# A fused RWKV and mixture-of-experts layer on eight cores: norms by halves, a moved transpose, one bias product, paced weight loads, zeros as filler

## The chip, the cores and the metric

One Trainium2 chip, all eight NeuronCores, one program on each and no traffic between them. The metric is the device time in microseconds of the slowest core. The kernel is written by hand: each engine's instruction stream is written out in order, and semaphores are the only order between engines.

## The reference

```python
xn = _layernorm(x)                      # x: (4, 1024, 128)
x  = x + attn(xn) + moe(xn)

# attn: token-shift mixes of h = ln1(xn)
k, v, r = (h*tm + shift(h)*(1-tm)) @ att_{k,v,r}w.T   # three products
rwkv = sigmoid(r) * _wkv(time_decay, time_first, k, v) # a scan over all 1024 steps
y = xn + rwkv @ att_ow.T
h2 = ln2(y); xk, xr = mixes of h2 and shift(h2)
attn = y + sigmoid(xr @ f_rw.T) * (relu(xk @ f_kw.T)**2 @ f_vw.T)

# moe: 8 experts, hidden 512, two of them per token by softmax(x @ Wr.T)
for e in range(8):
    w_e = share of expert e for each token
    out += w_e * (gelu(x @ W1[e].T + b1[e]) @ W2[e].T + b2[e])
```

All data is float32. The input setup spreads the weights and biases, so no term can be dropped.

## The kernel before

Each core owns 512 consecutive tokens (TOK) of one of the four sequences, as NT = 4 tiles of 128 tokens; a second set of 512, the prefix, is the first half of the same sequence, from which a core recomputes the state that its scan starts with. The channel count is 128, so one product of 128 channels by 512 tokens fills one PSUM bank.

Experts. `up(e)` (line 208) does the four blocks of 128 hidden units of expert e; each block is a `split_mm` of three products of 512 columns (lines 199 to 201): both factors are split into a rounded part (`_hi`, type fp32r) and a rest (`_lo`). Three PSUM banks `H` are used in turn, so block i waits for the gelu of block i-3. ScalarE evaluates gelu out of PSUM (line 390). `down(e)` (line 217) multiplies with W2 in full float32, 16 products that each show as two matmuls, and VectorE adds the weighted result in `take_y(e)` (line 514). Before `up(e)`, W1 of expert e must be rounded by ScalarE (`round_w1`, line 380) and its rest taken by VectorE (`split_w1`, line 491).

Attention. VectorE and ScalarE form the normalised prefix and own tokens; the prefix is `zp_tok`, the own tokens `z_tok`. TensorE transposes them (`turn`, line 205), ScalarE applies the layer norm's scale and bias (`hp`, `hm`), VectorE mixes each token with the one before (`xkp`, `xk`, `xvp`, ...), TensorE multiplies (lines 280 to 298: k and v of the prefix and of the own tokens, then r), and VectorE and ScalarE run the scans. The result `rw` goes through `attention_out` (line 313), a second norm, and the channel mix (`gate_in`, `channel_in`, `channel_out`).

Start. SyncE's queue loads x_own, W1 of expert 0, the prefix and so on, with all expert weights queued without waits (lines 174 to 188). VectorE takes the moments of x_own (line 477, 480), ScalarE the roots, VectorE the reciprocals (line 525) and the normalised tiles `xn_tok` (line 528). TensorE transposes them (line 249), ScalarE rounds them to `x_hi` (line 401), VectorE takes `x_lo` (line 539). Until then TensorE runs `keep_busy` products of the tile `warm` (line 234), which holds ones.

Order of TensorE's stream, lines 253 to 371: nine products of the first three blocks, eight small ones for the router's logits (lines 267, 268), transpose of the own tokens, fourth block, transpose of the prefix, `up(1)`, k of the prefix (280), k of the own tokens (283), v of the prefix (285), `down(0)`, three blocks of `up(2)`, `down(1)`, v and r of the own tokens (293 to 298), the last block of `up(2)`, transpose of the token weights `w_tok` (303), `up(3)`, the bias products `w_tok` by `b2` (310), then from line 356: `down(2)`, `up(4)`, `down(3)`, `attention_out`, `up(5)`, `down(4)`, `up(6)`, `turn_h2`, `down(5)`, `up(7)` and the channel mix.

```python
            for n in range(NT):
                last = mm(tile(A[1], n), wT[:, n * P:(n + 1) * P], b2_sb[:], start=True, stop=True)
            last.then_inc(b2_ps, 1)
```

Of the kernel before, what the change touches and what calls it, by code (L numbers as in the profile page):

```python
# [28 lines left out]
G_BUFS = 3  # L29
PRE_N = TOK - 1  # L30
# [3 lines left out]
def build(nc, x_own, x_pre, small, kvr, mats, b2, w12, out):  # L34
# [3 lines left out]
    with ExitStack() as ctx:  # L38
# [29 lines left out]
        root, r = sb("root", [P, 2 * NT]), sb("r", [P, 2 * NT])  # L68
# [3 lines left out]
        neg_mean, shift = sb("neg_mean", [P, NT]), sb("shift", [P, NT])  # L72
# [8 lines left out]
        share2, share, w_tok = (sb(n, [P, NT, EXP]) for n in ("share2", "share", "w_tok"))  # L81
        wT = sb("wT", [EXP, TOK])
# [32 lines left out]
        def vec(col):  # L115
# [3 lines left out]
        x_own_in, x_pre_in, small_in, kvr_in = sem("x_own_in"), sem("x_pre_in"), sem("small_in"), sem("kvr_in")  # L119
# [9 lines left out]
        w1_rounded0, w1_rounded, w1_split = sem("w1_rounded0"), sem("w1_rounded"), sem("w1_split")  # L129
# [15 lines left out]
        logit_ps, logit_sb, gap_ready, ed_ready, w_ready, wT_ps, wT_sb, b2_ps, acc_ready = (  # L145
            sem(n) for n in ("logit_ps", "logit_sb", "gap_ready", "ed_ready", "w_ready", "wT_ps", "wT_sb", "b2_ps",
# [26 lines left out]
        def _(sp):  # L173
            sp.dma_start(x_tok[:], x_own).then_inc(x_own_in, 16)
# [20 lines left out]
        def _(pe):  # L195
# [12 lines left out]
            def up(e, ms=range(HC)):  # L208
                pe.wait_ge(w1_split, e + 1)
                for m in ms:  # L210
# [4 lines left out]
                    split_mm(H[i % 3][:], w1_hi[:, e, cols], w1_lo[:, e, cols], x_hi[:], x_lo[:]).then_inc(up_done, 1)  # L215
# [64 lines left out]
            mm(A[0][:], kvr_sb[:, 0, :], xkp[:], start=True, stop=True).then_inc(kp_ps, 1)  # L280

# [4 lines left out]
            down(0)  # L286
# [87 lines left out]
        def _(act):  # L374
            act.dma_start(small_sb[:], small).then_inc(small_in, 16)
            A_ = nc.scalar.activation

            def round_w1(e):
                act.wait_ge(w1_in[e], 16)
                A_(w1_hi[:, e], w_sb[:, e, 0, :], ACT.Copy).then_inc(w1_rounded, 1)  # L380
# [13 lines left out]
            act.wait_ge(own_stats, 1)  # L394
            A_(column(root[:, 0:NT]), mv[:, :, 1:2], ACT.Sqrt, bias=eps[:, 0:1])

            A_(column(root[:, NT:]), mv[:, :, 1:2], ACT.Sqrt, bias=eps_sq[:, 0:1], scale=1.0 + EPS).then_inc(roots_own, 1)
            nc.scalar.preload_act_table(ACT.Gelu)
            for i in range(2):
                act.wait_ge(xT_ps, i + 1)  # L400
                A_(x_hi[:, 2 * i * P:2 * (i + 1) * P], (A[0], Y[0])[i][:, 0:2 * P], ACT.Copy).then_inc(x_rounded, 1)
            act.wait_ge(shift_ready, 1)
            for n in range(NT):
                last = A_(z_tok[:, n, :], x_tok[:, n, :], ACT.Identity, bias=shift[:, n:n + 1],
                          scale=r[:, NT + n:NT + n + 1])
# [5 lines left out]
            gelu(0, range(3, HC))  # L411
            act.wait_ge(zmT_ps, 1)
            A_(hm[:, 1:], A[1][:], ACT.Identity, bias=vec(LN1_B), scale=vec(LN1_W)).then_inc(hm_ready, 1)
            gelu(1, range(0, 1))
# [3 lines left out]
            gelu(1, range(1, HC))  # L418
# [24 lines left out]
            A_(wT[:], A[0][0:EXP, :], ACT.Copy).then_inc(wT_sb, 1)  # L443
# [19 lines left out]
        def _(dve):  # L463
# [11 lines left out]
            def moments(src, bn_, mv_, n_tiles, signal=None):  # L475

                last = [step(V.bn_stats(bn_[:, n, :], src[:, n, :])) for n in range(n_tiles)]  # L477
                for n in range(n_tiles):
                    after(last[n])
                    u = V.bn_aggr(mv_[:, n, :], bn_[:, n, :])  # L480
                    if signal is not None and n == n_tiles - 1:
                        u.then_inc(signal, 1)
                        dve.wait_ge(signal, 1)
                    else:
                        u = step(u)
                if signal is None:
                    after(u)

            def split_w1(e):
                dve.wait_ge(w1_rounded, e)  # L490
                V.tensor_tensor(w1_lo[:, e], w_sb[:, e, 0, :], w1_hi[:, e].bitcast(f32), ALU.subtract)\  # L491
# [29 lines left out]
            dve.wait_ge(x_own_in, 16)  # L521
            moments(x_tok, bn, mv, NT, own_stats)
            neg = step(V.tensor_scalar(column(neg_mean[:]), mv[:, :, 0:1], -1.0, None, ALU.mult))
            dve.wait_ge(roots_own, 1)
            V.reciprocal(r[:], root[:]).then_inc(rstd_own, 1)
            dve.wait_ge(rstd_own, 1)
            for n in range(NT):
                V.tensor_scalar(xn_tok[:, n, :], x_tok[:, n, :], mv[:, n, 0:1], r[:, n:n + 1],  # L528
                                ALU.subtract, ALU.mult).then_inc(norm_x, 1)
            after(neg)  # L530
            V.tensor_tensor(shift[:], neg_mean[:], r[:, NT:], ALU.mult).then_inc(shift_ready, 1)
            dve.wait_ge(w1_in[0], 16)
            V.tensor_copy(w1_hi[:, 0], w_sb[:, 0, 0, :]).then_inc(w1_rounded0, 1)
            dve.wait_ge(w1_rounded0, 1)
            V.tensor_tensor(w1_lo[:, 0], w_sb[:, 0, 0, :], w1_hi[:, 0].bitcast(f32), ALU.subtract).then_inc(w1_split, 1)
            for i in range(2):
# [4 lines left out]
            dve.wait_ge(small_in, 16)  # L541
            dve.wait_ge(x_pre_in, 16)
# [66 lines left out]
            split_w1(3)  # L609
# [154 lines left out]
```

## Time and profile before

| | us |
|---|---|
| time, median of three runs | 92.53 |
| time, lowest and highest of the three | 84.07, 93.28 |
| the profiled execution: its time | 82.43 |
| the profiled execution: span of the slowest core, 5 | 80.6 |
| the profiled execution: spans of the eight cores | 79.8 to 80.6 |
| TensorE busy on core 5 | 75.1 (93%) |
| VectorE, ScalarE, GpSimd busy | 59.2, 44.4, 6.2 |

The span runs from the first to the last instruction; the profiled execution's own time is 1.83 us longer. Matmul ends are modelled, so durations of pipelined matmuls overlap; the spacing of their starts, or their share in the chain of work, tells what one costs. "Releaser" is what ended an idle time.

### The profile page before, as it was taken

Reading aid. Unit: us, or ns where it says so; the run is one execution under the profiler, and the core shown is the slowest. Engines: PE = TensorE matmul, PEld = TensorE weight load, DVE = VectorE, ACT = ScalarE, POOL = GpSimd, SP = SyncE. Lnnn points to the kernel's source line nnn. Section 1 sums busy time; section 2 is a strip of 40 time slices with the busy share of each in tenths; the row PEclk is TensorE's granted clock in tenths of the full one; section 3 lists DMA queues with packets and bytes.
Section 4 is the critical chain, followed back from the end, with each engine's and each line's share of the span. In section 5 each row is a group of like instructions: output and inputs, shape, how many; then the busy total and the mean of one; then the engine's idle time right before and its main releaser. Section 6 shows DMA issues by size and latency. Waiting matters only on the chain.

```text
span 80.6 us, 1326 instructions; the slowest of 8 cores (79.8 to 80.6 us)
## 1 busy us (share of the span) xinstructions
PE 75.1 (93%) x476; PEld 61.8 (77%) x476; DVE 59.2 (74%) x162; ACT 44.4 (55%) x73; POOL 6.2 (8%) x25
## 2 busy tenths in 40 slices
PE   2977989989999999999999999999999999999980
PEld 1313667555998976879989988998998889999970
DVE  3068979996999929999999999684199934660940
ACT  4219992999965987990079109607923981500000
POOL 6230050000000700000000001400000000000000
DMA  1979799999700000000000000000000000000022
GB/s 25 255 169 300 268 310 312 311 316 258 262 8 0 0 0 0 0 0 0 0 4 8 0 0 0 0 0 0 8 0 0 0 0 0 0 0 8 0 69 65
DMA packets 3623, 5.96 MB, mean 74 GB/s; under 512 B 536, under 2 KB 1184, under 8 KB 3616
## 3 DMA queue, kind: packets, MB, share of 16 engines
q1 hardware_dynamic: 3472, 5.84, 25.2%
q8 instruction: 4, 0.07, 0.3%
q10 hardware_dynamic: 144, 0.03, 0.3%
q14 instruction: 3, 0.02, 0.1%
HBM read 5.60 MB, written 0.26 MB: 73 GB/s over the span
## 4 chain that ended last, share of the span: by engine, by line
PE 80%; DVE 7%; DMA 5%; ACT 3%; issue 1%; ACTq 0%
PE ps_y L228 33%; PE ps_h L199 8%; PE ps_h L201 8%; PE ps_h L200 7%; DMA x_tok<-x_own 5%; PE ps_a L352 4%; PE ps_a L228 2%; PE ps_a L205 2%; DVE xn_tok L528 1%; PE ps_a L310 1%; PE ps_a L199 1%; PE ps_a L200 1%; PE ps_a L201 1%; PE ps_a L319 1%; PE ps_a L333 1%
## 5 line engine op out<-in xcount | busy, mean ns | idle before, releaser
L390 ACT ACTIVATE g<-ps_h,small_sb 128x512 f32<-128x512 f32 x32 | 21.1, 690 | 14.5 <-PE ps_h L201 14.3
L228 PEld LDWEIGHTS ps_y<-w_sb,g 128*128 128x128 f32 x240 | 28.0, 192 | 1.0 <-issue 0.5
L228 PE MATMUL ps_y<-w_sb,g 128*128 128x128 f32 x240 | 28.4, 275 | 0.0
L199 PE MATMUL ps_h<-x_hi,w_hi 128*128 128x512 f32 x29 | 12.4, 429 | 0.3 <-ACT g L390 0.3
L201 PE MATMUL ps_h<-x_hi,w_lo 128*128 128x512 f32 x29 | 11.4, 394 | 0.0
L200 PE MATMUL ps_h<-x_lo,w_hi 128*128 128x512 f32 x29 | 11.4, 394 | 0.0
L491 DVE TENSOR_TENSOR w_lo<-w_sb,w_hi 128x512 fp32r<-128x512 f32 x7 | 4.8, 683 | 5.2 <-ACT w_hi L380 5.2
L514 DVE SCALAR_TENSOR_TENSOR acc<-ps_y,w_tok,acc 128x128 f32<-128x128 f32 x24 | 6.7, 343 | 0.8 <-PE ps_y L228 0.8
L234 PE MATMUL ps_h<-warm 128*128 128x512 bf16 x13 | 5.1, 525 | 2.4 <-DVE warm L517 1.5
L199 PEld LDWEIGHTS ps_h<-x_hi,w_hi 128*128 128x128 f32 x29 | 5.5, 189 | 2.2 <-ACT g L390 1.2
L201 PEld LDWEIGHTS ps_h<-x_hi,w_lo 128*128 128x128 f32 x29 | 5.4, 188 | 1.3
L200 PEld LDWEIGHTS ps_h<-x_lo,w_hi 128*128 128x128 f32 x29 | 5.5, 190 | 0.8
L234 PEld LDWEIGHTS ps_h<-warm 128*128 128x128 bf16 x13 | 1.6, 127 | 5.2 <-issue 2.0
L683 DVE TENSOR_TENSOR kk<-kk 128x512 f32<-128x512 f32 x4 | 2.8, 693 | 3.1 <-ACT kk L460 3.1
L380 ACT ACTIVATE w_hi<-w_sb 128x512 fp32r<-128x512 f32 x7 | 4.4, 623 | 0.0
L477 DVE BATCH_NORM_STATS2 bn<-x_tok 128x6 f32<-128x128 f32 x9 | 1.9, 281 | 2.9 <-DMA x_tok<-x_own 2.9
L352 PE MATMUL ps_a<-mats_sb,kk 128*128 128x128 f32 x32 | 3.7, 275 | 0.0
L352 PEld LDWEIGHTS ps_a<-mats_sb,kk 128*128 128x128 f32 x32 | 3.7, 192 | 0.0
L460 ACT ACTIVATE kk<-ps_a 128x512 f32<-128x512 f32 x4 | 2.4, 598 | 2.2 <-PE ps_a L201 1.9
L723 POOL TENSOR_TENSOR r<-var,neg_half 128x5 f32<-128x5 f32 x1 | 1.2, 1166 | 22.3 <-DVE var L657 22.3
L721 POOL TENSOR_TENSOR ed<-euler,gap 128x4 f32<-128x4 f32 x1 | 1.4, 1447 | 14.4 <-DVE gap L599 14.4
L686 DVE SCALAR_TENSOR_TENSOR th<-th,ps_a 128x512 f32<-128x512 f32 x1 | 0.7, 686 | 2.4 <-PE ps_a L352 2.4
(174 smaller groups left out, 109.1 us busy)
## 6 DMA issues: line engine op xcount, KB each, us to landing
w_sb<-w SPq DMA_DIRECT2D x16, 256.0 KB, 7.7
mats_sb<-mats SPq DMA_DIRECT2D x1, 640.0 KB, 9.3
x_tok<-x_own SPq DMA_DIRECT2D x1, 256.0 KB, 3.7
xp_tok<-x_pre SPq DMA_DIRECT2D x1, 256.0 KB, 5.0
out<-out_sb SPq DMA_DIRECT2D x4, 64.0 KB, 1.7
kvr_sb<-kvr SPq DMA_DIRECT2D x1, 192.0 KB, 5.4
small_sb<-small ACTq DMA_DIRECT2D x1, 26.5 KB, 3.8
b_sb<-b SPq DMA_DIRECT2D x1, 4.0 KB
```

Of the source, the lines that this page charges most:

```text
L199: mm(dst, w_h, a_h, start=True, stop=False)
L200: mm(dst, w_h, a_l, start=False, stop=False)
L201: return mm(dst, w_l, a_h, start=False, stop=True)
L228: last = mm(dst, g[:, e % G_BUFS, m, n * P:(n + 1) * P], w_sb[:, e, 1, m * P:(m + 1) * P], start=(m == 0), stop=(m == HC - 1))
L234: mm(H[0][:], warm[:, 0:P], warm[:], start=True, stop=True)
L352: last = mm(tile(A[0], n), kk[:, j, n * P:(n + 1) * P], mats_sb[:, FV_W + j * P:FV_W + (j + 1) * P], start=(j == 0), stop=(j == HC - 1))
L380: A_(w1_hi[:, e], w_sb[:, e, 0, :], ACT.Copy).then_inc(w1_rounded, 1)
L390: A_(g[:, e % G_BUFS, m, :], H[i % 3][:], ACT.Gelu, bias=vec(B1 + i)).then_inc(gelu_done, 1)
L460: A_(kk[:, j, :], A[1 + j % 2][:], ACT.Relu).then_inc(relu_done, 1)
L491: V.tensor_tensor(w1_lo[:, e], w_sb[:, e, 0, :], w1_hi[:, e].bitcast(f32), ALU.subtract)\
L514: V.scalar_tensor_tensor(out=acc[:, n, :], in0=tile(Y[e % 2], n), scalar=w_tok[:, n, e:e + 1], in1=before[:, n, :], op0=ALU.mult, op1=ALU. ...
L683: V.tensor_tensor(kk[:, j, :], kk[:, j, :], kk[:, j, :], ALU.mult).then_inc(kk_ready, 1)
```

## The change

- x_own is loaded in two halves of 128 KB, the first by SyncE's queue, the second by ScalarE's queue, ahead of `small`. Moments, roots, reciprocals and normalised tiles are worked by halves, and the two root tables `root` and `r` are laid out by half. The negated mean is folded into `shift`.
- Of the filler, the three products between the stages of the norm are gone, and one is added behind the first pair of transposes. `warm` holds zeros.
- The table load for gelu stands behind the rounding of x instead of ahead of it.
- VectorE, not ScalarE, rounds W1 of expert 1, behind the prefix moments; the router weights are split ahead of those moments.
- TensorE does the first block of `up(1)` ahead of the prefix transpose; half of `down(0)` stands between k of the prefix and k of the own tokens. ScalarE's gelus follow the same order.
- `split_w1(3)` stands behind `take_y(0)`, `split_w1(5)` ahead of `take_y(2)`, and the sum of the bias into `acc` behind `take_y(2)`.
- Bias: `w_tok` is written three times side by side; one transpose turns the 96 columns; `wT` is [96, 128] in three parts (rounded, rounded, rest) and `b2` is block-diagonal, [96, 512], its middle third the rest. GpSimd makes the rests. One product replaces four.
- The rounded W1 has four buffers instead of eight; the loads of experts 3 to 7 wait for blocks of `up`.

```diff
@@ sync
-            sp.dma_start(x_tok[:], x_own).then_inc(x_own_in, 16)
+            sp.dma_start(x_tok[:, 0:2, :], x_own[0]).then_inc(x_own_in[0], 16)
...
-            sp.dma_start(b2_sb[:], b2).then_inc(b2_in, 16)
             sp.dma_start(w_sb[:, 2, 1, :], w12[2, 1]).then_inc(w2_in[2], 16)
             for e in range(3, EXP):
+                sp.wait_ge(up_done, HC * (e - 3) + 1)
                 sp.dma_start(w_sb[:, e, 0, :], w12[e, 0]).then_inc(w1_in[e], 16)
                 sp.dma_start(w_sb[:, e, 1, :], w12[e, 1]).then_inc(w2_in[e], 16)
+                if e == 3:
+                    sp.dma_start(b2_sb[:], b2).then_inc(b2_in, 16)
@@ tensor
             keep_busy(8)
             pe.wait_ge(const_ready, 8)
-            pe.wait_ge(x_own_in, 16)
-            keep_busy(1)
-            pe.wait_ge(own_stats, 1)
-            keep_busy(1)
-            pe.wait_ge(rstd_own, 1)
-            keep_busy(1)
             for n in range(NT):
                 pe.wait_ge(norm_x, n + 1)
                 last = nc.tensor.transpose(tile(XT[n // 2], n % 2), xn_tok[:, n, :], ident[:])
                 if n % 2:
                     last.then_inc(xT_ps, 1)
-            keep_busy(2)
+                    keep_busy((1, 2)[n // 2])
...
             up(0, range(3, HC))
+            up(1, range(0, 1))
             pe.wait_ge(norm_zp, 1)
             turn(A[2], zp_tok, range(NT)).then_inc(zpT_ps, 1)
-            up(1)
+            up(1, range(1, HC))
...
             mm(A[0][:], kvr_sb[:, 0, :], xkp[:], start=True, stop=True).then_inc(kp_ps, 1)
+            down(0, (0, 1))
...
-            down(0)
+            down(0, (2, 3))
...
-            for n in range(NT):
-                last = nc.tensor.transpose(tile(A[0], n)[0:EXP, :], w_tok[:, n, :], ident[:])
-            last.then_inc(wT_ps, 1)
+            nc.tensor.transpose(A[0][0:3 * NT * EXP, 0:P], w_thrice[:].rearrange("p o n e -> p (o n e)"), ident[:])\
+              .then_inc(wT_ps, 1)
             up(3)
             pe.wait_ge(rt_ready, 2)
-            pe.wait_ge(wT_sb, 1)
-            pe.wait_ge(b2_in, 16)
-            for n in range(NT):
-                last = mm(tile(A[1], n), wT[:, n * P:(n + 1) * P], b2_sb[:], start=True, stop=True)
-            last.then_inc(b2_ps, 1)
+            pe.wait_ge(wT_sb, 2)
+            pe.wait_ge(wT_split, 1)
+            pe.wait_ge(b2_split, 1)
+            mm(A[1][:], wT[:], b2_parts[:], start=True, stop=True).then_inc(b2_ps, 1)
@@ scalar
+            act.dma_start(x_tok[:, 2:NT, :], x_own[1]).then_inc(x_own_in[1], 16)
             act.dma_start(small_sb[:], small).then_inc(small_in, 16)
...
-            nc.scalar.preload_act_table(ACT.Gelu)
+            for h in range(2):
+                act.wait_ge(own_stats, h + 1)
+                variances = mv[:, 2 * h:2 * h + 2, 1:2]
...
             for i in range(2):
                 act.wait_ge(xT_ps, i + 1)
                 A_(x_hi[:, 2 * i * P:2 * (i + 1) * P], (A[0], Y[0])[i][:, 0:2 * P], ACT.Copy).then_inc(x_rounded, 1)
+            nc.scalar.preload_act_table(ACT.Gelu)
...
-            round_w1(1)
-            gelu(0, range(0, 3))
+            gelu(0)
+            gelu(1, range(0, 1))
...
-            A_(wT[:], A[0][0:EXP, :], ACT.Copy).then_inc(wT_sb, 1)
+            A_(wT[:], A[0][0:3 * NT * EXP, 0:P], ACT.Copy).then_inc(wT_sb, 1)
+            A_(wT_full[2 * NT * EXP:], A[0][2 * NT * EXP:3 * NT * EXP, 0:P], ACT.Copy).then_inc(wT_sb, 1)
@@ vector
-            V.memset(warm[:], 1.0).then_inc(warm_ready, 1)
+            V.memset(warm[:], 0.0).then_inc(warm_ready, 1)
...
+            for h in range(2):
+                dve.wait_ge(roots_own, h + 1)
+                V.reciprocal(r[:, h].rearrange("p k n -> p (k n)"), root[:, h].rearrange("p k n -> p (k n)"))\
+                 .then_inc(rstd_own, 1)
+                dve.wait_ge(rstd_own, h + 1)
+                for n in range(2 * h, 2 * h + 2):
+                    V.tensor_scalar(xn_tok[:, n, :], x_tok[:, n, :], mv[:, n, 0:1], r[:, h, 0, n % 2:n % 2 + 1],
+                                    ALU.subtract, ALU.mult).then_inc(norm_x, 1)
...
+            dve.wait_ge(w1_in[1], 16)
+            V.tensor_copy(w1_hi[:, 1], w_sb[:, 1, 0, :]).then_inc(w1_rounded01, 1)
...
-            split_w1(3)
...
             take_y(0)
+            split_w1(3)
...
             take_y(1)
             split_w1(4)
-            dve.wait_ge(b2_ps, 1)
-            dve.wait_ge(y_taken, NT * 2)
-            V.tensor_tensor(flat(acc[:]), flat(acc[:]), A[1][:], ALU.add).then_inc(acc_ready, 1)
...
+            split_w1(5)
             take_y(2)
-            split_w1(5)
+            dve.wait_ge(y_taken, NT * 3)
+            dve.wait_ge(b2_ps, 1)
+            V.tensor_tensor(flat(acc[:]), flat(acc[:]), A[1][:], ALU.add).then_inc(acc_ready, 1)
@@ gpsimd
+            pool.wait_ge(b2_in, 16)
+            G.tensor_copy(b2_parts[:], b2_sb[:]).then_inc(b2_rounded, 1)
+            pool.wait_ge(b2_rounded, 1)
+            G.tensor_tensor(b2_parts[rest], b2_sb[rest], b2_parts[rest].bitcast(f32), ALU.subtract).then_inc(b2_split, 1)
+            pool.wait_ge(wT_sb, 2)
+            G.tensor_tensor(wT[third], wT_full[third], wT[third].bitcast(f32), ALU.subtract).then_inc(wT_split, 1)
```

## Rows read from the trace of the kernel before

**Rows 1.** The page: span, and busy time of the engines.
```profile
span 80.6 us, 1326 instructions; the slowest of 8 cores (79.8 to 80.6 us)
PE 75.1 (93%) x476; PEld 61.8 (77%) x476; DVE 59.2 (74%) x162; ACT 44.4 (55%) x73; POOL 6.2 (8%) x25
```
**Rows 2.** Spans and granted clock of two cores.
```profile
core 3: 79.8 us, clock 1.000
core 5: 80.6 us, clock 1.000
```
**Rows 3.** Core 5 by stretches: PE, PEld, DVE, ACT, POOL busy, PEclk, DMA share, GB/s.
```profile
1.50:5.15 3.65, 3.65 (x9) 1.07 (x9) 0.78 (x5) 0.96 (x1) 1.44 (x11) 1.00 0.93 209
...
11.00:16.47 5.47, 5.13 (x28) 3.72 (x28) 4.76 (x17) 3.88 (x8) 0.92 (x1) 1.00 1.01 318
16.47:32.34 15.87, 15.87 (x96) 12.63 (x97) 13.28 (x34) 13.25 (x22) 1.45 (x1) 1.00 0.33 99
32.34:78.16 45.82, 45.80 (x327) 41.83 (x326) 34.23 (x78) 20.78 (x34) 1.17 (x1) 1.00 0.01 4
```
**Rows 4.** Core 5, the chain that ended last, in order of time: start, us, what.
```profile
0.74 3.65 DMA x_tok<-x_own
...
6.43 1.11 DVE xn_tok L528 x4
...
8.59 0.75 DVE x_lo L539 x2
...
10.77 0.20 DVE wr_parts L548
...
11.01 0.28 PE ps_y L267
...
17.44 0.86 PE ps_a L280 x2
18.30 0.86 PE ps_a L283 x2
...
20.02 3.57 PE ps_y L228 x32
...
31.90 0.44 PE ps_a L303 x4
32.34 0.23 PE ps_h L199
...
35.11 1.08 PE ps_a L310 x8
...
46.32 0.22 PE ps_a L317 x2
```
**Rows 5.** Core 3, VectorE's first instructions on x_own.
```profile
3.74 0.87 DVE L477 BATCH_NORM_STATS2 bn<-x_tok 128x6 f32<-128x128 f32 x4 [2.19 <-DMA x_tok<-x_own]
```
**Rows 6.** Core 5, timeline to 17 us.
```profile
1.88 0.57 POOL L712 IOTA ages<- 128x511 f32 x1
...
8.40 0.96 PE L257 MATMUL ps_h<-x_hi,w_hi 128*128 128x512 f32 x3
...
11.95 1.12 DVE L553 TENSOR_SCALAR zp_tok<-xp_tok,mvp,rp 128x128 f32<-128x128 f32 x4 [0.40 <-POOL rp L719]
...
15.61 0.75 DVE L495 SCALAR_TENSOR_TENSOR xkp<-difp,small_sb,hp 128x512 f32<-128x512 f32 x1
```
**Rows 7.** Core 5, timeline from 26 to 46 us.
```profile
29.84 0.69 DVE L491 TENSOR_TENSOR w_lo<-w_sb,w_hi 128x512 fp32r<-128x512 f32 x1 [1.55 <-ACT w_hi L380]
30.17 0.60 ACT L437 ACTIVATE vx<-ps_a 128x512 f32<-128x512 f32 x1 [0.35 <-PE ps_a L293]
...
31.17 0.19 DVE L615 TENSOR_TENSOR w_tok<-share,g 128x32 f32<-128x32 f32 x1
...
37.15 0.68 DVE L628 TENSOR_TENSOR acc<-acc,ps_a 128x512 f32<-128x512 f32 x1
...
45.06 0.69 DVE L647 SCALAR_TENSOR_TENSOR rw<-num,den 128x513 f32<-128x513 f32 x1
```

More of the change, by code:

```diff
@@ L29 @@
 G_BUFS = 3
+W1_BUFS = 4
 PRE_N = TOK - 1
@@ L80, in build @@
         m1, m2, f1, f2, gap, ed, dn, g1 = (sb(n, [P, NT]) for n in ("m1", "m2", "f1", "f2", "gap", "ed", "dn", "g1"))
-        share2, share, w_tok = (sb(n, [P, NT, EXP]) for n in ("share2", "share", "w_tok"))
-        wT = sb("wT", [EXP, TOK])
+        share2, share = sb("share2", [P, NT, EXP]), sb("share", [P, NT, EXP])
+        w_thrice = sb("w_thrice", [P, 3, NT, EXP])
+        w_tok = w_thrice[:, 0]
+        wT_full, wT = sb("wT_full", [3 * NT * EXP, P]), sb("wT", [3 * NT * EXP, P], f32r)
         x_hi, x_lo = sb("x_hi", [P, TOK], f32r), sb("x_lo", [P, TOK], f32r)
@@ L116, in vec @@
             return small_sb[:, col:col + 1]
-        x_own_in, x_pre_in, small_in, kvr_in = sem("x_own_in"), sem("x_pre_in"), sem("small_in"), sem("kvr_in")
+        x_own_in = [sem(f"x_own_in{h}") for h in range(2)]
+        x_pre_in, small_in, kvr_in = sem("x_pre_in"), sem("small_in"), sem("kvr_in")
         mats_in, b2_in = sem("mats_in"), sem("b2_in")
@@ L214, in up @@
                     cols = slice(m * P, (m + 1) * P)
-                    split_mm(H[i % 3][:], w1_hi[:, e, cols], w1_lo[:, e, cols], x_hi[:], x_lo[:]).then_inc(up_done, 1)
+                    split_mm(H[i % 3][:], w1_hi[:, b, cols], w1_lo[:, b, cols], x_hi[:], x_lo[:]).then_inc(up_done, 1)
             def down(e, tiles=range(NT)):
@@ L404, in _ @@
                 last = A_(z_tok[:, n, :], x_tok[:, n, :], ACT.Identity, bias=shift[:, n:n + 1],
-                          scale=r[:, NT + n:NT + n + 1])
+                          scale=r[:, n // 2, 1, n % 2:n % 2 + 1])
             last.then_inc(norm_zm, 1)
-            round_w1(1)
-            gelu(0, range(0, 3))
+            gelu(0)
+            gelu(1, range(0, 1))
             act.wait_ge(zpT_ps, 1)
             A_(hp[:, 1:], A[2][:], ACT.Identity, bias=vec(LN1_B), scale=vec(LN1_W)).then_inc(hp_ready, 1)
-            gelu(0, range(3, HC))
+            gelu(1, range(1, 2))
             act.wait_ge(zmT_ps, 1)
             A_(hm[:, 1:], A[1][:], ACT.Identity, bias=vec(LN1_B), scale=vec(LN1_W)).then_inc(hm_ready, 1)
-            gelu(1, range(0, 1))
+            gelu(1, range(2, HC))
             act.wait_ge(negw_ready, 1)
@@ L479, in moments @@
                     after(last[n])
[L480 to L487, printed above, removed]
+                    u = step(V.bn_aggr(mv_[:, n, :], bn_[:, n, :]))
+                after(u)
             def split_w1(e):
-                dve.wait_ge(w1_rounded, e)
-                V.tensor_tensor(w1_lo[:, e], w_sb[:, e, 0, :], w1_hi[:, e].bitcast(f32), ALU.subtract)\
+                dve.wait_ge(w1_rounded, e - 1)
+                b = e % W1_BUFS
+                V.tensor_tensor(w1_lo[:, b], w_sb[:, e, 0, :], w1_hi[:, b].bitcast(f32), ALU.subtract)\
                  .then_inc(w1_split, 1)
@@ L524, in _ @@
[L524 to L531, printed above, removed]
+            for h in range(2):
+                tiles = range(2 * h, 2 * h + 2)
+                dve.wait_ge(x_own_in[h], 16)
+                stats = [step(V.bn_stats(bn[:, n, :], x_tok[:, n, :])) for n in tiles]
+                for n, s_ in zip(tiles, stats):
+                    after(s_)
+                    u = V.bn_aggr(mv[:, n, :], bn[:, n, :])
+                    if n % 2:
+                        u.then_inc(own_stats, 1)
+                    else:
+                        step(u)
@@ new lines, in _ @@
+            for h in range(2):
+                dve.wait_ge(roots_own, h + 1)
[5 more added lines that the diff above has]
+                                    ALU.subtract, ALU.mult).then_inc(norm_x, 1)
@@ L749 @@
     w12 = lay(np.stack([w1, w2], axis=1))
-    b2 = lay(a(L0_ffn_b2))
+    b2 = np.zeros((NT, EXP, NT, CH), np.float32)
+    for n in range(NT):
+        b2[n, :, n] = a(L0_ffn_b2)
+    b2 = lay(np.concatenate([b2.reshape(NT * EXP, NT * CH)] * 3))
     maps = []
@@ L754 @@
         b, half = divmod(core, HALVES)
-        maps.append(dict(x_own=lay(x[b, half]), x_pre=lay(x[b, 0]), small=smalls[half], kvr=kvr, mats=mats, b2=b2,
+        halves = lay(x[b, half].reshape(P, 2, 2 * CH).transpose(1, 0, 2)).reshape(2, P, 2, CH)
+        maps.append(dict(x_own=halves, x_pre=lay(x[b, 0]), small=smalls[half], kvr=kvr, mats=mats, b2=b2,
                          w12=w12))
```

58 lines of the change are left out of this document (32 added, 26 removed).

## The prediction

> **What bounds the kernel now.** I read the page's totals first: TensorE is busy 93% of an 80.6 us span, the next engine 74% [rows 1]. The busy times by stretch say where that share is complete: from 16.47 to 78.16 us TensorE has no gap worth a word (15.87 of 15.87 us, 45.80 of 45.82), while between 11.00 and 16.47 it lacks 0.34 us [rows 3]. So behind 16.47 only work taken off TensorE, or an earlier arrival of the whole stream, shortens the span. The chain of waits gives the start: x_own's load until 4.39 us, normalised tiles until 7.54, x_lo until 9.34, the router weights until 10.97, and only then the logits, at 11.01 [rows 4]. Cores 3 and 5 show that this start counts in full: the first statistics begin at 3.74 and 4.42 us, 0.68 apart [rows 4, 5], and the spans are 79.8 and 80.6 [rows 2].
>
> The granted clock is 1.000 in the profiled execution [rows 2, 3], whose own time is 82.43 us: 1.83 us lie around the span. The median of the three runs is 92.53, 10.1 above it; nothing in this trace shows where those 10.1 us lie. I work the sum against 82.43 and carry it to the median in proportion, 92.53/82.43 = 1.12, as if the same work ran slower there.
>
> **The change, part by part.**
>
> Halved load. The whole takes 3.65 us [rows 4]. Half as many bytes at the 209 GB/s of that stretch [rows 3] would land 128 KB/209 = 0.6 us earlier; but the other half comes over the second queue at the same time, and the norm needs both. Bounds: 0.5 us earlier and 0.2 later (more, smaller requests). I take 0.15 earlier, 4.25, near the whole load's row, as the bytes before the second half's end are the same.
>
> Norm by halves. Before, 3.15 us pass from landing to the last normalised tile (4.39 to 7.54). By halves, statistics and aggregates of a pair take half of the old 0.87 and 0.29, 0.6; the second pair ends at 1.25; the roots of the first pair run beside it. One reciprocal more (0.2) is paid between the pairs, and the four tiles still need 1.11 [rows 4]. I get 1.25 + 0.2 + 0.55 + 0.2 + 0.55 and some 0.1 of hand-overs: 2.85, so 0.3 less. The tiles end at 7.10, and x_lo, 1.80 behind them as before, at 8.90. The router split, some 0.35 us (two short instructions, the second 0.20 [rows 4]), now comes next: logits possible at 9.25. The first of the nine products ahead of them starts at 8.40 now [rows 6], 0.86 behind the last tile; so 7.96, and nine times 0.23 later it is 10.05. The logits begin about 1 us earlier than 11.01. The gelu table load, moved behind x_hi, is 1.28 us before the own tokens' normalisation; their transpose is wanted at 11.1, behind the logits, and comes about in time.
>
> What is late next: the prefix. Its moments start where the router split ends, 9.25 against 9.34; `zp_tok` thus ends about 13.0, not 13.07 [rows 6], and behind it VectorE still owes the top-expert picks and the differences, 2.54 us until `xkp` starts (13.07 to 15.61), and 0.75 for it [rows 6]: ready at 16.3, as now. Nearly the whole microsecond of TensorE's head start turns into idle: about 0.5 us ahead of the prefix transpose and 0.6 ahead of k of the prefix. That product moves from 17.44 [rows 4] to 16.3.
>
> Half of `down(0)` between the two k products costs 3.57/2 = 1.79 us of TensorE there [rows 4]. k of the own tokens ends at 16.3 + 0.86 + 1.79 + 0.86 = 19.8; now it ends at 19.16. Everything that hangs on it, its copy, the scan, both exponentials, v and r, comes 0.65 later. It would have cost nothing if `up(3)` did not wait for them. It does: the transpose of the token weights needs `vx`, now done at 30.77, then at 31.4 by this delay, and the next section moves that bound.
>
> `split_w1(3)` behind `take_y(0)`. Now VectorE stands idle from 28.29 to 29.84 and works 0.6 on it before the token weights, which are ready at 31.36, 0.9 us behind it [rows 7]. Without it they are ready at 28.29 + 0.65 + 0.9 plus a little for the threefold write, some 29.95; `take_y(0)`, four additions, ends at 31.05, the split at 31.65. `vx`, with the same rounding of W1 ahead of it on ScalarE, ends at 31.05 (now 30.77 [rows 7], partly waiting for its product). `up(3)` can begin at 31.75 instead of 32.34 [rows 4]: **0.6 us gained**, with TensorE idle for about 1 us before it. Bounds: 0 (all of the 0.65 and some mishandled order comes through) and 1.4 (the whole head start gets through).
>
> Transposes. Four take 0.44, one 0.11 [rows 4]; the 0.33 fall into that idle time and are worth nothing more.
>
> Bias product. Four full-float products take 1.08 us; the new one is rounded, 512 columns, and like each third of a split product 0.23 [rows 4]: **0.85 us gained**, in the stretch where TensorE is never idle. It hangs on three new things, the two copies of `wT` (ScalarE, under 0.5 us behind the last gelu of expert 2), the rest of `wT` and that of `b2` (GpSimd). GpSimd's only row of this size is the 511-element iota, 0.57 us [rows 6]; its three operations here cost between that and perhaps four times as much each. Those on `b2` start when the power ahead of the token weights is done, before 29.9, and are wanted at 34.6, some five microseconds; without that cover each late microsecond is a microsecond of span. I take nothing.
>
> Behind it. `take_y(1)` and `split_w1(4)` end 0.55 us earlier than now, and the 0.60 of the bias sum [rows 7] leaves the way of `rw`, so `rw` is ready at 44.5 rather than 45.7; `attention_out` stands at 46.32 - 1.45 = 44.87 [rows 4]. It just fits, with 0.3 to spare.
>
> Paced loads: expert 3's leave after the first `up` block, at some 10 us, and its W1 is rounded at about 30; the later ones have a whole expert's time. I cost them at nothing; what hides them is 15 us or more of TensorE's work, and one uncovered load would cost some 4 us (x_own's 3.65).
>
> Filler. Nine products of 512 columns take 3.65 us at the start, 0.42 each [rows 3], and later ones 0.23 [rows 4]: the first is the 1.2 GHz level, the second about the 2.4 GHz one, though the granted clock reads 1.00 in both. Now three more stand in the gap until the transposes, and two behind them; then TensorE will be idle there for over a microsecond, and three follow. I take 0, the upper bound is a rival's below. The Trainium skill (TensorE: Matmul & The Clock Gate, Part 1) states that the low level is the resting state and that activity releases it, which speaks against taking filler away; by it the sum would be that rival's. Zeros instead of ones change no duration that this trace shows.
>
> **Sum.** 0.6 + 0.85 = 1.45 us: span 79.15, profiled time about 81.0. On the median's scale 1.45 x 1.12 = 1.6: **90.9 us**, own range 89.9 to 91.9.
>
> **Rivals.**
>
> Full clock at the median, 81.0 to 82.6 us (0.28). The lowest run, 84.07, and the profile, 82.43, show that this program does run without the 10 us; if most of the later runs do, the time is 81.0 (profile) to 84.07 - 1.5 = 82.6. For it: zeros in place of ones, and loads spread over some 40 us, where now the DMA share is 1.01 until 16.47 and 0.01 behind 32.34 [rows 3]. Against it: the filler is 13 of 476 matmuls [rows 1], and the products that fill the other 60 us keep their data. The page just named says that dense products on three or more cores of a die bring the clock to 13/16 and that all-zero operands do not; by its figure the 61.7 us behind 16.47 would grow by 14 us, an estimate, against 10.1 seen. No row here shows that clock.
>
> The attention chain takes all (0.18). The half `down(0)` delays k by 0.65 or more, the prefix's hand-overs add a few tenths, or GpSimd's rests of `b2` and `wT` are late for the bias product. For it: `rw` has 0.3 us to spare, and GpSimd is unknown. Against: five microseconds of cover. Then the savings shrink to 0 to 0.5: 92.3.
>
> The low clock level lasts (0.09). If the idle gap before the transposes keeps TensorE at 0.42 per product from 7.96 us on, each microsecond of its work costs a second one. It has some 7.5 us of work until 16.3 and 1.1 us of idle to absorb it. The change breaks even when the extra reaches 1.45 + 1.1 = 2.55 us, a low level until about 13 us; lasting to 16.3 it costs 6.4 - 1.45, at the middle 2.5 us net: 92.53 + 2.5 x 1.12 = 95.3. Against it: four transposes and three fillers remain in that stretch, where now there are four and five.
>
> **How the numbers follow.** Forecast 0.45, full clock 0.28, chain 0.18, low level 0.09. Over 2%, about what a measurement of this kernel can tell from no change, is 1.65 us at full clock. Faster by more: 0.28, and 0.18 of the forecast's 0.45 (1.45 is just short of it, and its own error is some 0.6). Within 2%: the other 0.27 and the chain's 0.18. Slower: 0.09. The range goes from 80.4 (the full-clock case with 0.6 more gained) to 92.8 (the chain case and 0.5); it leaves out the low level and a little of each edge.
>
> **What would show it.** Right: first logit product at about 10.0 us; TensorE idle near 13 and 16 us and for about 1 us before `up(3)`; k of the own tokens ending near 19.8; `up(3)` at 31.75; one bias matmul of 512 columns; no gap from there on; span 79.2. Wrong: products of 512 columns more than 0.3 us apart behind 8 us; a wait of TensorE for GpSimd at the bias product or for `rw` ahead of `attention_out`; a wait of ScalarE for a weight load; a gap shorter than 0.5 us ahead of `up(3)`, which would mean that the start, not the attention chain, sets the gain.

## The result, and the profile after

| | before | changed |
|---|---|---|
| median of six runs, us | 88.25 | 84.76 |
| lowest of the six, us | 82.23 | 84.35 |
| ratio, disturbed runs left out | | 1.0238, 95% interval 1.0152 to 1.0323 |
| profiled execution: time, us | 82.43 | 85.03 |
| profiled execution: spans of the eight cores, us | 79.8 to 80.6 | 79.8 to 83.2 |

The change made the kernel 2.4% slower: the interval lies wholly above 1, though it doesn't say whether the loss is over 2%. The two medians say the opposite only because each also holds disturbed executions, with a lower granted clock on several cores, more of them (92 to 93 us) before the change than after (89 us); the ratio leaves them out, and for the changed kernel it rests on 84.49 and 85.03 us alone. The forecast was 1.45 us less at an undisturbed clock; measured are some 2 us more.

The page of the changed kernel, slowest core: its span, busy engines and, in 40 slices, TensorE's busy tenths and granted clock.

```profile
span 83.2 us, 1311 instructions; the slowest of 8 cores (79.8 to 83.2 us)
PE 75.8 (91%) x464; PEld 63.0 (76%) x464; DVE 60.8 (73%) x163; ACT 44.3 (53%) x75; POOL 10.4 (12%) x28
PE   4929999969999998499999999999999999999980
PEclk9998589999999999957999999999999999999999
```

Against [rows 1], TensorE is busy longer although it has less to do, and the row of clocks says why: two holes. The row is of one core, so the next view is that of all cores; before the change, all eight read 1.000.

```profile
core 0: 80.7 us, clock 1.000
core 1: 82.3 us, clock 0.979
core 2: 79.9 us, clock 1.000
core 3: 81.2 us, clock 0.979
core 4: 80.8 us, clock 1.000
core 5: 83.2 us, clock 0.957
core 6: 81.1 us, clock 1.000
core 7: 79.8 us, clock 1.000
```

Three readings of the clock appear, but they aren't the whole story, as cores 0, 4 and 6 read 1.000 and are about a microsecond longer than cores 2 and 7. To compare the cores I take x_own's late or early arrival (its landing) out: the measure is the time from the first statistics, VectorE's first instruction on x_own, to the start of the last output tile's addition. Before, it is 73.73 to 73.78 us on all eight cores. After:

| cores | first three products | low clock behind 32 us | first statistics to last output tile, us |
|---|---|---|---|
| 2, 7 | 0.97 us long in all | no | 73.74, 73.76 |
| 3 | 0.97 | yes | 75.41 |
| 0, 4, 6 | 1.66 | no | 74.56, 74.73, 74.84 |
| 1, 5 | 1.66 | yes | 76.58, 76.50 |

So the changed program in itself gained nothing (73.75 against 73.76), only the halved load comes a little sooner (first statistics at 3.69 us in the median of the cores, 4.11 before), and two losses of 0.8 to 1.1 and of 1.7 to 2.0 us come on top on some cores. Below, a core is called warm when it has neither, like 2 and 7, and cold when it has the first, the start at 1.66. The kernel's time is that of its slowest core.

**Where the gain went.** Core 7, undisturbed, by stretches as in [rows 3]:

```profile
11.00:15.90 4.90, 4.25 (x20) 3.06 (x20) 4.25 (x16) 4.88 (x9) 0.29 (x1) 1.00 0.87 255
15.90:30.90 15.00, 14.91 (x88) 11.51 (x89) 12.88 (x30) 11.11 (x20) 3.27 (x3) 1.00 0.29 90
30.90:32.50 1.60, 0.29 (x1) 0.12 (x1) 1.60 (x6) 1.41 (x4) 0.09 (x1) 1.00 0.00 0
32.50:77.40 44.90, 44.86 (x320) 41.34 (x320) 34.27 (x77) 20.06 (x32) 2.58 (x2) 1.00 0.09 28
```

TensorE is idle for 1.3 of the 1.6 us ahead of `up(3)`; nothing like it stands in [rows 3]. The chain of waits of that core leads back through VectorE, not TensorE, where [rows 4] had TensorE from 16.47 on. Lines: 285 is k of the prefix, 238 the half of `down(0)`, 289 k of the own tokens, 633 the first share operation, 497 `split_w1`, 317 the bias product.

```profile
15.91 1.10 PE ps_a L285 x2
17.01 1.78 PE ps_y L238 x16
18.79 0.87 PE ps_a L289 x2
...
19.69 0.61 ACT kx L432
...
20.32 1.28 DVE pp L607
...
29.06 1.14 DVE share L633
...
31.86 0.61 DVE w_lo L497
...
32.52 0.51 PE ps_h L208
...
35.58 0.24 PE ps_a L317
```

x_own lands at 3.63 us on this core, so `up(3)` begins 28.89 behind the landing. Before it was 32.34 - 4.39 = 27.95 [rows 4]; the forecast was 31.75 - 4.25 = 27.5. The 32.34 of that chain is where the transposes' modelled end stands; the first product itself starts earlier, in the timeline of core 5 before the change:

```profile
32.09 0.48 PE L199 MATMUL ps_h<-x_hi,w_hi 128*128 128x512 f32 x1
```

From the first statistics to the start of that product it is 27.67 before and 28.86 on core 7 now, 1.19 later; the same 1.19 us come back behind it, most of them with the bias product. Two links are longer than forecast. `kx` begins 16.02 behind the first statistics, where it was 14.78 before. And a 32-element operation takes over a microsecond. The timeline beside it:

```profile
28.19 0.60 POOL L748 CAST b_parts<-b_sb 96x512 fp32r<-96x512 f32 x1
...
28.87 1.26 POOL L750 TENSOR_TENSOR b_parts<-b_sb,b_parts 32x512 fp32r<-32x512 f32 x1
28.88 0.18 DVE L632 RECIPROCAL g<-dn 128x4 f32<-128x4 f32 x1
28.98 1.21 DVE L633 TENSOR_TENSOR share<-pick,ed 128x32 f32<-128x32 f32 x1
```

VectorE's operation ends, at 30.19, where GpSimd's ends, at 30.13. The one behind it, of the same size, takes 0.19.

**Where the losses come from.** Core 1 around the gap, by stretches:

```profile
32.90:34.00 1.10, 0.45 (x2) 0.40 (x3) 1.10 (x2) 0.43 (x3) 0.57 (x1) 1.00 0.00 0
34.00:37.50 3.50, 3.50 (x10) 2.73 (x9) 3.46 (x7) 1.42 (x3) 0.94 (x1) 0.51 0.43 116
37.50:41.00 3.50, 3.50 (x29) 3.32 (x29) 1.88 (x5) 1.85 (x3) 0.00 (x0) 1.00 0.09 34
```

Half the granted clock, right behind the idle gap. The counts of 10 and 29 matmuls can't be compared, as most of the 29 have 128 columns; products of 512 columns on that core start 0.43 us apart in the low stretch and 0.23 behind it:

```profile
35.08 0.63 PE L209 MATMUL ps_h<-x_lo,w_hi 128*128 128x512 f32 x1
35.51 0.63 PE L210 MATMUL ps_h<-x_hi,w_lo 128*128 128x512 f32 x1
...
37.54 0.40 PE L209 MATMUL ps_h<-x_lo,w_hi 128*128 128x512 f32 x1
37.77 0.40 PE L210 MATMUL ps_h<-x_hi,w_lo 128*128 128x512 f32 x1
```

And the start on core 0, which has a granted clock of 1.000 all along:

```profile
1.19 3.60 PE L244 MATMUL ps_h<-warm 128*128 128x512 bf16 x8 [1.19 <-DVE warm L523]
5.74 0.66 PE L253 MATMUL ps_a<-ident,xn_tok 128*128 128x128 f32 x2 [0.95 <-DVE xn_tok L544]
```

The filler ends at 4.79, TensorE is idle for 0.95 us, and its first three real products take 1.28 us of the chain, 0.43 each: the 1.2 GHz level, which the granted clock of this core doesn't show. Only core 5's row has it, as its first hole. The length of the gap doesn't tell the cores apart: the cold ones stood idle for 0.67, 0.74, 0.95, 1.12 and 1.80 us ahead of the transposes (cores 1, 4, 0, 6, 5), the others for 0.66, 1.27 and 1.40 (cores 3, 7, 2). Core 7:

```profile
5.69 0.49 PE L253 MATMUL ps_a<-ident,xn_tok 128*128 128x128 f32 x2 [1.27 <-DVE xn_tok L544]
```

### The profile page after: what moved, and what is told of

Read it like the earlier page. It is cut to its first block, busy times and chain, and to the rows that moved or that the text cites. A ratio compares the mean times of both kernels' runs of the same rounds, so it can differ in the third digit from the quotient of the medians.

```text
span 83.2 us, 1311 instructions; the slowest of 8 cores (79.8 to 83.2 us)
## 1 busy us (share of the span) xinstructions
PE 75.8 (91%) x464; PEld 63.0 (76%) x464; DVE 60.8 (73%) x163; ACT 44.3 (53%) x75; POOL 10.4 (12%) x28
## 4 chain that ended last, share of the span: by engine, by line
PE 69%; DVE 18%; DMA 4%; ACT 4%; issue 1%; DVEq 0%; ACTq 0%
PE ps_y L238 26%; PE ps_h L208 7%; PE ps_h L210 6%; PE ps_h L209 6%; DMA x_tok<-x_own 4%; PE ps_a L358 4%; PE ps_a L238 2%; PE ps_h L261 2%; ACT g L398 2%; DVE pp L607 2%; PE ps_h L264 2%; DVE w_lo L497 1%; DVE share L633 1%; PE ps_a L285 1%; PE ps_a L214 1%
## 5 line engine op out<-in xcount | busy, mean ns | idle before, releaser
L208 PE MATMUL ps_h<-x_hi,w_hi 128*128 128x512 f32 x29 | 13.0, 447 | 1.3 <-DVE w_lo L497 1.3
L209 PE MATMUL ps_h<-x_lo,w_hi 128*128 128x512 f32 x29 | 12.1, 416 | 0.0
L210 PE MATMUL ps_h<-x_hi,w_lo 128*128 128x512 f32 x29 | 12.0, 415 | 0.0
L497 DVE TENSOR_TENSOR w_lo<-w_sb,w_hi 128x512 fp32r<-128x512 f32 x6 | 4.1, 683 | 4.6 <-ACT w_hi L388 4.6
L520 DVE SCALAR_TENSOR_TENSOR acc<-ps_y,w_thrice,acc 128x128 f32<-128x128 f32 x24 | 6.7, 343 | 0.6 <-PE ps_y L238 0.5
L244 PE MATMUL ps_h<-warm 128*128 128x512 bf16 x11 | 4.6, 563 | 1.2 <-DVE warm L523 1.2
L388 ACT ACTIVATE w_hi<-w_sb 128x512 fp32r<-128x512 f32 x6 | 3.7, 623 | 0.0
L530 DVE BATCH_NORM_STATS2 bn<-x_tok 128x6 f32<-128x128 f32 x4 | 0.9, 276 | 3.1 <-DMA x_tok<-x_own 3.1
L607 DVE TENSOR_TENSOR_SCAN pp<-negw,pp,kx 128x512 f32<-128x512 f32 x1 | 1.3, 1285 | 1.7 <-ACT kx L432 1.7
```

The source lines that it names most:

```text
L208: mm(dst, w_h, a_h, start=True, stop=False)
L209: mm(dst, w_h, a_l, start=False, stop=False)
L210: return mm(dst, w_l, a_h, start=False, stop=True)
L244: mm(H[0][:], warm[:, 0:P], warm[:], start=True, stop=True)
L388: A_(w1_hi[:, e % W1_BUFS], w_sb[:, e, 0, :], ACT.Copy).then_inc(w1_rounded, 1)
L497: V.tensor_tensor(w1_lo[:, b], w_sb[:, e, 0, :], w1_hi[:, b].bitcast(f32), ALU.subtract)\
```

## The experiments

All ratios are to the kernel before on the same chip. A "low stretch" is one core of one execution whose mean granted clock was below 0.985; executions over 88 us are left out of these counts. The changed kernel had 12 of them in 32, with at least one in each execution. The kernel before had 0 in 200 beside e1 to e4, 3 in 152 beside e5 to e8 and 5 in 136 beside e9 to e11. A mean doesn't say where in the run the clock was low; in the traces of the changed kernel and of e3 it was behind the gap ahead of `up(3)` on each such core (1, 3, 5, and core 3 in e3).

**e1: fill the gap ahead of `up(3)`.**

```diff
               .then_inc(wT_ps, 1)
+            pe.wait_ge(gelu_done, 10)
+            keep_busy(6)
             up(3)
```

> The changed kernel with six filler products (of zeros, 512 columns) between the transpose of the token weights and up(3), where TensorE now stands idle for about 1.5 us. Theory G (that idle gap lets TensorE's clock fall to 1.2 GHz for some microseconds on those cores where it does, 3 of 8 in the profile, 1.7 us each time): no granted clock under 1.00 between 31 and 42 us on any core; slowest core under 81.5 us unless the start dips; time 1.5 to 2 us under the changed kernel's fast runs, so 0.98 to 1.00 of the kernel before. Rival (the dips are the chip's response to all eight cores' load and come wherever they come): dips of 3 to 4 us stay on some cores, time as the changed kernel, 1.02 of the kernel before.

Measured: 1.0048 (1.0014 to 1.0083), against 1.0234 for e3, the changed kernel with ones, on the same chip; low stretches 2 in 80. Core 1, TensorE:

```profile
30.70 1.46 PE L244 MATMUL ps_h<-warm 128*128 128x512 bf16 x6
32.18 0.50 PE L208 MATMUL ps_h<-x_hi,w_hi 128*128 128x512 f32 x1
```

Six useless products make the kernel some 1.5 us faster and save nothing else: four warm cores still take 73.75 to 73.80 us. So the clock falls because of the idle gap. A fifth core, whose x_own landed first, took 74.23; the reason is open. The ratio missed the upper end of the expected range by half a percent, since three of eight cores still started at the low level (74.65 to 74.93 us).

**e2: GpSimd's subtraction beside VectorE's scan.**

```diff
-            pool.wait_ge(gap_ready, 1)
-            G.tensor_tensor(ed[:], euler[:], gap[:], ALU.pow).then_inc(ed_ready, 1)
...
             G.tensor_copy(b2_parts[:], b2_sb[:]).then_inc(b2_rounded, 1)
             pool.wait_ge(b2_rounded, 1)
+            pool.wait_ge(kx_ready, 2)
             G.tensor_tensor(b2_parts[rest], b2_sb[rest], b2_parts[rest].bitcast(f32), ALU.subtract).then_inc(b2_split, 1)
+            pool.wait_ge(b2_split, 1)
+            pool.wait_ge(gap_ready, 1)
+            G.tensor_tensor(ed[:], euler[:], gap[:], ALU.pow).then_inc(ed_ready, 1)
```

> The changed kernel with GpSimd's two operations on b2 moved ahead of the wait for the gap, the subtraction beside VectorE's scan of pp. Theory C (GpSimd's 1.26 us subtraction holds up VectorE's share operation, 1.21 us instead of 0.16): share back to 0.16 to 0.25 us, up(3) about 0.9 us earlier after x_own's landing (28.0 instead of 28.9 us behind it), spans of cores without a clock dip near 79.0, and fewer dips as TensorE's gap shrinks to some 0.6 us. Rival (share is slow for another reason, its broadcast operand or a late ed): share stays over 1 us and nothing moves.

Measured: 1.0085 (1.0047 to 1.0123), low stretches 1 in 72, `up(3)` unmoved on warm cores (28.8 behind the first statistics). Core 7, timeline:

```profile
19.91 1.28 DVE L607 TENSOR_TENSOR_SCAN pp<-negw,pp,kx 128x512 f32<-128x512 f32 x1 [1.49 <-ACT kx L432]
20.03 2.23 POOL L748 TENSOR_TENSOR b_parts<-b_sb,b_parts 32x512 fp32r<-32x512 f32 x1 [3.60 <-ACT kx L432]
...
21.11 1.69 DVE L497 TENSOR_TENSOR w_lo<-w_sb,w_hi 128x512 fp32r<-128x512 f32 x1
```

The share stall went, as expected; a stall of the same microsecond came to `w_lo`. The scan, which I had taken to be out of the way, held GpSimd up first (2.23 us instead of 1.26), then GpSimd held `w_lo` up (1.69 instead of 0.68). That is the two engines taking turns, and it explains why the time did not move. The clock did profit: the idle time is spread over two places, 0.27 us ahead of `up(3)` and 0.97 ahead of `up(2)`, and the low stretches are gone.

```profile
22.86 0.51 PE L208 MATMUL ps_h<-x_hi,w_hi 128*128 128x512 f32 x1 [0.97 <-DVE w_lo L497]
```

So this gap of 0.97 us, which all eight cores have, brought no low stretches as the one of 1.3 did. No run shows what tells them apart, the length or what stands around them.

**e6: the same subtraction on VectorE.** GpSimd only rounds, ahead of the power that makes `ed`.

```diff
+            dve.wait_ge(b2_rounded, 1)
+            V.tensor_tensor(b2_parts[rest], b2_sb[rest], b2_parts[rest].bitcast(f32), ALU.subtract).then_inc(b2_split, 1)
             dve.wait_ge(kx_ready, 2)
...
+            pool.wait_ge(b2_in, 16)
+            G.tensor_copy(b2_parts[:], b2_sb[:]).then_inc(b2_rounded, 1)
             pool.wait_ge(gap_ready, 1)
```

> The changed kernel with the rest of b2 taken by VectorE, in its 1.7 us wait for the k of the own tokens; GpSimd only rounds. Theory C (two engines' TENSOR_TENSORs hold each other up: share 1.21 us beside GpSimd's subtraction in the changed kernel, w_lo 1.61 us in e2): both stalls gone, share 0.16, w_lo 0.6, up(3) 27.9 us behind x_own's landing instead of 28.9, warm cores 72.8 us from landing to the last output tile instead of 73.8; cold starts stay on some cores; ratio 0.995 to 1.01. Rival (a microsecond saved on VectorE there is lost to the wait for vx or to rw): still 73.8.

Measured: 0.9974 (0.9942 to 1.0006), low stretches 2 in 80; `up(3)` 27.8 behind the first statistics, warm cores 72.7 to 73.0 us. Core 0:

```profile
28.74 0.16 DVE L636 TENSOR_TENSOR share<-pick,ed 128x32 f32<-128x32 f32 x1
```

The whole 1.05 us of the stall comes back as time of the warm cores, which shows that it stood on the path. The gap ahead of `up(3)` shrinks to 0.27 us with it. Three cores started cold (73.8 to 74.3 us).

**e7: `down(0)` whole behind v of the prefix.**

```diff
             mm(A[0][:], kvr_sb[:, 0, :], xkp[:], start=True, stop=True).then_inc(kp_ps, 1)
-            down(0, (0, 1))
...
-            down(0, (2, 3))
+            down(0)
```

> The changed kernel with down(0) whole behind v of the prefix, as in the kernel before. Theory D (half of down(0) between the two k products delays the scan and with it up(3)): k of the own tokens ends 1.6 us earlier, up(3) 1.4 us earlier behind the landing (27.5), warm cores 72.3 to 72.6 us from landing to the last output tile. Rival (TensorE is then short of work or hits the same wait elsewhere, the gap only moves): 73.5 to 73.8.

Measured: 0.9897 (0.9838 to 0.9957). `kx` begins 14.7 instead of 16.0 behind the first statistics, `up(3)` at 27.5 instead of 28.8, five warm cores take 72.4 to 72.6 us, a sixth 72.91, two cold ones 73.3 and 73.5. The half `down(0)` cost 1.3 us of the path; without it `up(3)` waits for nothing, though the share operation still takes 1.21 us. So the gains of e6 and e7 can't be added.

**e5: the start fillers back**, on top of e1.

```diff
             pe.wait_ge(const_ready, 8)
+            pe.wait_ge(x_own_in[0], 16)
+            keep_busy(1)
+            pe.wait_ge(own_stats, 1)
+            keep_busy(1)
+            pe.wait_ge(rstd_own, 1)
+            keep_busy(1)
```

> The kernel of run e1_gap_filled with the three start fillers put back (behind the landing of the first half, behind its statistics, behind its reciprocal). Theory S (TensorE's idle gap of about a microsecond ahead of the first transposes leaves it at the 1.2 GHz level on some cores: first three products spaced 0.43 us, x_own's landing to last store-ready 74.7 us instead of 73.8): no core with first products at 0.43, every core 73.8 us from landing to the last output tile's start, time 0.990 to 0.997 of the kernel before. Rival (the cold start comes from something else, such as the load or the halves): 3 of 8 cores stay cold, ratio 1.005 as e1.

Measured: 0.9961 (0.9938 to 0.9984), low stretches 0 in 64, the first three products 0.96 to 0.97 us on all eight cores, 73.73 to 74.18 us. Core 5, TensorE:

```profile
1.19 4.87 PE L244 MATMUL ps_h<-warm 128*128 128x512 bf16 x11 [1.19 <-DVE warm L531]
5.86 0.67 PE L259 MATMUL ps_a<-ident,xn_tok 128*128 128x128 f32 x2
```

With both gaps filled and nothing else, the changed kernel is no longer slower. On six of the eight cores the time is within 0.15 us of the 73.75. Over all profiled runs of the changed kernel and its variants without the start fillers (e1, e2, e3, e6, e7), 17 of 48 cores started cold; with them (e5, e8, e9, e10) none of 32. The fillers add products and take the idle time away at once, so which of the two counts is not shown.

**e3 and e4: ones or zeros.** The filler tile's memset alone: ones in the changed kernel, zeros in the one before.

> The changed kernel with ones in the filler tile, as before. If zeros matter to the clock: more or deeper low-clock executions (over 90 us as the kernel before has), or fewer dips at 8 to 11 us. If they do not: the same times as the changed kernel, 84.3 to 85.0 us fast, ratio about 1.02.

> The kernel before with zeros in the filler tile, nothing else. If zeros alone take the 92 us executions away: none over 90 us in its rounds. If they do nothing: the same spread as the kernel before, fast runs within 0.5%.

Measured: e3 1.0234 (1.0158 to 1.0310), as the changed kernel, with 14 low stretches in 40; e4 1.0009 (0.9966 to 1.0053), 3 in 80. What the filler multiplies is worth nothing that these runs show; that it is there is. One core of e4's trace did start cold (74.30 us), the only one among the 24 of before, e4 and e11. The executions at 92 us, which the rival laid in part to ones, came with zeros too, two of ten in e5, and not once in the 25 of the kernel before beside e3 and e4.

**e8: e7, the start fillers and VectorE's subtraction together.**

> The changed kernel with all three: start fillers back, down(0) whole, the rest of b2 on VectorE. By theories S, C and D together TensorE's own work is the bound from the ninth product on: up(3) at 27.2 to 27.4 us behind the landing, 72.0 to 72.4 us from landing to the last output tile on all cores, no clock dip and no cold start, ratio 0.975 to 0.985. If one of them is wrong: 0.985 to 1.00.

Measured: 0.9851 (0.9818 to 0.9884), no low stretch in 32, but 72.65 to 73.34 us where 72.0 to 72.4 were expected. Core 5:

```profile
15.19 0.71 POOL L752 CAST b_parts<-b_sb 96x512 fp32r<-96x512 f32 x1 [4.21 <-DMA b_sb<-b]
15.35 1.10 DVE L600 TENSOR_TENSOR dif<-hm 128x512 f32<-128x512 f32 x1
```

The rounding, moved ahead with the rest, met `dif`, which took 1.10 us; before the change `dif` took 0.68. `dif` leads to k of the own tokens.

**e9: e7 and the start fillers only**, GpSimd's work where the change has it.

> The changed kernel with the three start fillers back and down(0) whole, GpSimd's work on b2 left where the change put it. Theory (the stall of share costs nothing once up(3) waits for TensorE and not for VectorE, and in e8 moving GpSimd's rounding of b2 ahead held up VectorE's dif, 1.11 instead of 0.61 us): 72.3 to 72.6 us from the first statistics to the last output tile on all cores, no cold start, no dip, ratio 0.975 to 0.983, a few tenths of a us under e8 (0.985). Rival (e8's 72.9 is the cost of the start fillers, which hold up the transposes): 72.8 to 73.2 here too, ratio as e8.

Measured: 0.9802 (0.9753 to 0.9850), no low stretch in 48, 72.43 to 72.47 us on seven cores and 72.69 on one, spans 78.1 to 78.9. With e10 this is the fastest version, faster than both kernels; whether by more than 2% the interval leaves open. Core 5, what TensorE waits for longest (line 291 is k of the prefix, 294 k of the own tokens):

```profile
PE ps_h L244 <- DVE warm L528: 1.2, 1, 1.2
PE ps_a L291 <- DVE xkp L506: 0.6, 1, 0.6
PE ps_a L294 <- DVE xk L506: 0.2, 1, 0.2
```

The share operation is still held up by GpSimd here, 1.21 us, and it costs nothing: with the scan 1.3 us earlier, `up(3)` waits for TensorE.

**e10: e9 with all weight loads queued without waits.**

```diff
-                sp.wait_ge(up_done, HC * (e - 3) + 1)
```

> The kernel of e9 with all weight loads queued without waits, as in the kernel before. If the pacing is worth nothing: the same within 0.3%, and x_own lands at the same time, 3.2 to 4.0 us. If the pacing frees the start of the load queue: first statistics later by 0.3 us or more here (before: 4.04 to 4.42 on most cores).

Measured: 0.9797 (0.9743 to 0.9850), 72.43 to 72.91 us. The pacing is worth nothing and costs nothing here.

**e11: the stacked bias product alone in the kernel before** (with four W1 buffers, which make room for it).

> The kernel before with the stacked bias product alone (and the four W1 buffers that make room for it). TensorE is never idle there, so its 1.08 + 0.44 us become 0.23 + 0.11: 1.1 to 1.2 us less, 72.6 us from the first statistics to the last output tile, ratio 0.985 to 0.988. Rival (GpSimd's subtraction, which now falls beside VectorE's idle time, or the wait for the rest of wT costs it back): 73.2 to 73.8, ratio 0.993 to 1.00.

Measured: 1.0042 (1.0002 to 1.0082), 74.02 to 74.08 us: the 1.2 us of products went, and 0.3 us was lost. Core 7, what TensorE waits for (line 321 is the attention output, 203 an `up` block):

```profile
PE ps_a L321 <- DVE rw L654: 1.1, 1, 1.1
...
PE ps_h L203 <- DVE w_lo L496: 0.3, 1, 0.3
```

In the kernel before, TensorE was never idle, but `rw` was hardly earlier than needed: 45.06 + about 0.65 against 46.32 [rows 4, 7]. Taken off TensorE, most of the time is handed over to the wait for `rw`. `rw` also came 0.27 us later behind the first statistics than before: on core 7 the operation that makes `e2v` takes 0.88 instead of 0.67 beside GpSimd's subtraction for `wT`, the cost that the rival named. That the gain needs the moves of the bias sum and of `split_w1` is argued from the order of VectorE's work; no run has the product with one of these moves. The gap of 1.1 us ahead of the attention output, on all eight cores, brought no more low stretches (3 in 96) than the kernel before had beside it (5 in 136).

## Why the prediction was wrong

The forecast was 1.45 us faster, as 0.6 from an earlier `up(3)` and 0.85 from the bias product, with nothing for the filler. The sign was wrong. That the measured median, 84.76, lies between 80.4 and 92.8 speaks for nothing, as this range holds both signs.

- **"Filler. I take 0"** failed, and is the smaller of the two losses: filling the start moves the ratio from 1.0048 (e1) to 0.9961 (e5). The rival at 0.09 had named it: the first products are 0.43 us apart on five of eight cores, which is also the first of the prediction's own signs of being wrong. The low level lasted only until 9 to 11 us and cost 0.8 to 1.1 us per cold core, where the rival had 2.5 net. The argument against it, that about as many operations stand in that stretch as before, looked behind the start of the transposes only: ahead of them, three fillers are gone and TensorE stands idle in one piece (0.95 us on core 0), where on core 5 before the change it was 0.47 and 0.43 around a filler. Why some cores start cold and others don't stays open.
- **"With TensorE idle for about 1 us before it"** was forecast and left unpriced, and is the larger loss: filling this gap moves the ratio from 1.0234 (e3) to 1.0048 (e1). I priced idle time as lost time only. It measured 1.3 us, and it drops the clock behind it on a third of the core executions, 1.7 to 2.0 us each; with eight cores, each execution has one. TensorE had no such gap before, so no row of before could show the price, and I should have asked what a new gap does and not only how long it is.
- **`up(3)`, "0.6 us gained"**, was a loss of 0.94 in the terms of the sum, and of 1.19 from start to start. Of the 1.4 us between forecast and result, 0.95 to 1.05 is the share operation held up by GpSimd (e6). I had bounded GpSimd's operations by its iota and found five microseconds of cover, for TensorE's wait; I did not ask what they do to VectorE while they run. The other 0.4 is k of the own tokens: k of the prefix began 0.2 late and took 1.10 instead of 0.86, so that the half `down(0)` cost 1.3 and not the 0.65 of the sum (e7). The split into 1.0 and 0.4 is one reading of a single path: e7 alone gives back 1.3, e6 alone 1.05.
- **The bias product, 0.85 us**: right in size (0.24 for 1.08). It counts here, in the 1.19 us that come back behind `up(3)`; alone it counts nothing (e11), as `rw` then stays where it was.
- **The start**: 2.85 us from landing to the last normalised tile was forecast, 2.89 is measured on core 7 (3.63 to 6.52). The landing came 0.4 us earlier in the median, not 0.15; on the slowest core, 5, it came as late as ever (4.40).
- **Paced loads at nothing, zeros at nothing**: right (e10, e3, e4). The case of a full clock by zeros is not borne out: 92 us came with zeros too (e5).

The Trainium skill (SBUF — State Buffer, Who interferes with whom) states that a VectorE instruction with two SBUF inputs contends with a GpSimd instruction that reads SBUF, and that whichever comes first keeps the other out until it is done. The traces agree: share 1.21 us instead of 0.16 beside GpSimd's subtraction, and in e2 first GpSimd (2.23 instead of 1.26), then `w_lo` (1.69 instead of 0.68). VectorE's operation on a PSUM operand, `ages`, beside GpSimd's rounding took its usual 0.68. I had this rule at hand and priced GpSimd's work without it.

## What to carry to other kernels

When TensorE is the bound, count its idle gaps in the forecast, also those that a shorter way to the same wait leaves: here a gap of 1.3 us, worth nothing in the sum, cost up to two behind it, and the slowest of eight cores collected it every time, while gaps of 0.97 and 1.1 us elsewhere cost no clock. A few filler products in the gap paid for themselves; an order of work without the gap paid more (e9). Before work is moved to GpSimd, look at which VectorE operations with two inputs in SBUF will run beside it, and place it beside others. And a product taken off a saturated engine is worth its time only if the next wait has room: read how long ahead of its use each operand is ready.

## What the runs showed of the hardware

- An idle gap of TensorE of 1.3 us was followed by a granted clock near one half in a third of the core executions (12 of 32, and 14 of 40 in e3); once it was filled (e1) or cut to 0.27 us (e2, e6), low stretches were down to 2 of 80, 1 of 72 and 2 of 80, no more than the kernel before has in places. Gaps of 0.97 us (e2) and 1.1 us (e11) at other places brought none on top. The same core and program fall into it in one execution and not in the next.
- The low level at the start does not show in the granted clock of core 0, which reads 1.000 while products of 512 columns are 0.43 us apart. The spacing of the products has to be read beside it.
- A scan of VectorE, too, holds a GpSimd subtraction up: 2.23 us instead of 1.26.
